# Memory read: sums of squares and gate logits computed in 32-column strips, gates divided on the output

### What does this kernel compute?

```python
pr = jnp.einsum('bnD,hDd->bhnd', h, W_real)
pi = jnp.einsum('bnD,hDd->bhnd', h, W_imag)
pr, pi = _normalize(pr, pi)                 # divided by sqrt(sum of squares)
...
raw = (1.0 - p)[..., None] * (ov_re * ov_re + ov_im * ov_im) + p[..., None] / d
attn = raw / (raw.sum(axis=-1, keepdims=True) + 1e-08)
out_h = jnp.einsum('bhns,hsD->bhnD', attn, values)
gates = jax.nn.softmax(concat @ gate_w.T + gate_b, axis=-1)
combined = jnp.einsum('bhnD,bnh->bnD', out_h, gates)
attn_out = combined @ out_w.T + out_b
h1 = h + attn_out
```

### What does the change do?

The sums of squares and the gate logits now have the constants as the weight, 32 columns wide (padded with zeros), and the 128x128 data as the moving side, 32 columns at a time, each block into its own 32 partitions of PSUM. VectorE turns each 32x32 block with a transpose. The factor `1 - p` is inverted once, ahead of the loop. The gates' exponentials are taken with a per-token bias and a sum in the same ScalarE instruction; they are applied undivided, and the output of the mix is scaled by the reciprocal of the sum. The output bias is added in the first loop.

```diff
-    VO, VG = sb("vo", [P, 4, D]), sb("vg", [P, 4, QH])
+    VO, VG = sb("vo", [P, 4, D]), sb("vg", [P, 4, 32])
+    inverse_rest, lengths, scores = sb("inverse_rest", [P, T, QH]), sb("lengths", [P, 2, 32]), sb("gate_scores", [P, 2, 32])
...
+            pool.memset(VG[:, :, :], 0.0).then_inc(cleared.sem, 1)
+            pool.wait_ge(cleared.sem, cleared.after(1))
             pool.memset(xt[C:C + 1, :, :], 1.0).then_inc(ones_ready.sem, 1)
 
-            pool.wait_ge(x_turned.sem, x_turned.after(T))
+            def add_bias(t):
+                pool.wait_ge(x_turned.sem, x_turned.after(t + 1))
+                pool.tensor_tensor(H1[:, t, :], H1[:, t, :], w["ob"][:, :], ALU.add).then_inc(biased.sem, 1)
 
             def add_squares(t):
                 pool.wait_ge(overlap_ready.sem, overlap_ready.after(t + 1))
@@ -2327,15 +2332,13 @@
                 pool.tensor_tensor(AT[:, t % 3, :, :], ov[:, :, 0, :], ov[:, :, 1, :], ALU.add).then_inc(summed.sem, 1)
 
             def gate(t):
-                pool.wait_ge(gates_ready.sem, gates_ready.after(t + 1))
+                pool.wait_ge(gates_exped.sem, gates_exped.after(t + 1))
                 if t >= 2:
                     pool.wait_ge(gated_turned.sem, gated_turned.after(t - 1))
                 pool.tensor_tensor(GA[:, t % 2, :, :], AT[:, t % 3, :, :], wide(gt[:, t % 2, :]), ALU.mult).then_inc(gated_ready.sem, 1)
 
-            def add_bias(t):
-                pool.tensor_tensor(H1[:, t, :], H1[:, t, :], w["ob"][:, :], ALU.add).then_inc(biased.sem, 1)
-
-            in_stages(k, (1, add_squares), (3, gate), (0, add_bias))
+            in_stages(k, (0, add_bias))
+            in_stages(k, (1, add_squares), (3, gate))
...
-                    pe.matmul(ps[:, 3, 2 * g:2 * g + 2], SQ[:, t % 2, g, :], w["pair"][:, :], start=True, stop=True)
+                    for b in range(P // 32):
+                        rows = slice(32 * b, 32 * b + 32)
+                        pe.matmul(ps[rows, 3, 0:32], w["pick"][:, g, :], SQ[:, t % 2, g, rows], start=(g == 0), stop=(g == NG - 1))
...
-                    pe.wait_ge(logits_shifted.sem, logits_shifted.after(t))
+                    pe.wait_ge(scores_turned.sem, scores_turned.after(t))
                 for n in range(4):
-                    last = pe.matmul(ps[:, 5, 0:QH], ATT[:, t % 2, n, :], VG[:, n, :], start=(n == 0), stop=(n == 3))
+                    for b in range(P // 32):
+                        rows = slice(32 * b, 32 * b + 32)
+                        last = pe.matmul(ps[rows, 5, 0:32], VG[:, n, :], ATT[:, t % 2, n, rows], start=(n == 0), stop=(n == 3))
...
             def exps(t):
                 act.wait_ge(logits_shifted.sem, logits_shifted.after(t + 1))
-                act.activation(gt[:, t % 2, :], gt[:, t % 2, :], ACT.Exp).then_inc(gates_exped.sem, 1)
+                m = t % 2
+                if t >= 4:
+
+                    act.wait_ge(mix_added.sem, mix_added.after(t - 3))
+                act.activation(gt[:, m, :], gt[:, m, :], ACT.Exp, bias=lowest[:, m:m + 1], scale=-1.0,
+                               accum_out=total[:, t % 4:t % 4 + 1]).then_inc(gates_exped.sem, 1)
...
-            dve.tensor_scalar(one_minus_p[:, :, :], p_share[:, :, :], -1.0, 1.0, ALU.mult, ALU.add)
+            link(dve.tensor_scalar(one_minus_p[:, :, :], p_share[:, :, :], -1.0, 1.0, ALU.mult, ALU.add))
+            dve.reciprocal(inverse_rest[:, :, :], one_minus_p[:, :, :])
+            dve.tensor_scalar(w["gb"][:, :], w["gb"][:, :], -1.0, None, ALU.mult)
...
-                n2 = ps[:, 3, 0:QH].rearrange("p (g j) -> p j g", j=2)
-                dve.tensor_scalar(a.rearrange("p (j g) -> p j g", j=2), n2, 1e-24, None, ALU.max).then_inc(alpha_ready.sem, 1)
+                dve.transpose(lengths[:, t % 2, :], ps[:, 3, 0:32]).then_inc(alpha_ready.sem, 1)
                 dve.wait_ge(alpha_ready.sem, alpha_ready.after(t + 1))
+                link(dve.scalar_tensor_tensor(a, lengths[:, t % 2, 0:QH], 1e-24, inverse_rest[:, t, :], ALU.max, ALU.mult))
                 link(dve.reciprocal(a, a))
-                link(dve.tensor_tensor(a, a, one_minus_p[:, t, :], ALU.mult))
...
             def shift(t):
+
                 m = t % 2
+                x = gt[:, m, :]
                 dve.wait_ge(logits_in.sem, logits_in.after(t + 1))
-                link(dve.tensor_tensor(gt[:, m, :], ps[:, 5, 0:QH], w["gb"][:, :], ALU.add))
-                link(dve.tensor_reduce(st[:, m:m + 1], gt[:, m, :], AX.X, ALU.max))
-                dve.tensor_scalar(gt[:, m, :], gt[:, m, :], st[:, m:m + 1], None, ALU.subtract).then_inc(logits_shifted.sem, 1)
-
-            def gates(t):
-                m = t % 2
+                dve.transpose(scores[:, m, :], ps[:, 5, 0:32]).then_inc(scores_turned.sem, 1)
+                dve.wait_ge(scores_turned.sem, scores_turned.after(t + 1))
+                if t >= 2:
+                    dve.wait_ge(gated_ready.sem, gated_ready.after(t - 1))
+                link(dve.tensor_tensor(x, w["gb"][:, :], scores[:, m, 0:QH], ALU.subtract))
+                dve.tensor_reduce(lowest[:, m:m + 1], x, AX.X, ALU.min).then_inc(logits_shifted.sem, 1)
+
+            def share(t):
+
+                s = total[:, t % 4:t % 4 + 1]
                 dve.wait_ge(gates_exped.sem, gates_exped.after(t + 1))
-                link(dve.tensor_reduce(st[:, m:m + 1], gt[:, m, :], AX.X, ALU.add))
-                link(dve.reciprocal(st[:, m:m + 1], st[:, m:m + 1]))
-                dve.tensor_scalar(gt[:, m, :], gt[:, m, :], st[:, m:m + 1], None, ALU.mult).then_inc(gates_ready.sem, 1)
+                link(dve.reciprocal(s, s))
 
             def add(t):
                 dve.wait_ge(mix_in.sem, mix_in.after(t + 1))
                 dve.wait_ge(biased.sem, biased.after(t + 1))
-                dve.tensor_tensor(H1[:, t, :], H1[:, t, :], ps[:, 7, 0:D], ALU.add).then_inc(mix_added.sem, 1)
+                dve.scalar_tensor_tensor(H1[:, t, :], ps[:, 7, 0:D], total[:, t % 4:t % 4 + 1], H1[:, t, :], ALU.mult, ALU.add).then_inc(mix_added.sem, 1)
 
             k.dve.start()
-            in_stages(k, (2, attend), (1, alpha), (3, shift), (5, add), (3, gates))
+            in_stages(k, (2, attend), (1, alpha), (3, shift), (5, add), (4, share))
...
-    a["a2_pair"] = (np.arange(P)[:, None] // 64 == np.arange(2)[None]).astype(np.float32)
+    own_head = np.arange(P)[:, None, None] // 64 * 4 + np.arange(4)[None, :, None]
+    a["a2_pick"] = (np.arange(32)[None, None] == own_head).astype(np.float32)
```

More of the change, by code:

```diff
@@ L2301, in memory_read @@
     al, rs, pr = sb("alpha", [P, 2, QH]), sb("row_sum", [P, 2, QH]), sb("p_part", [P, 2, QH])
-    gt, st = sb("gates", [P, 2, QH]), sb("gate_stat", [P, 2])
+    gt, lowest, total = sb("gates", [P, 2, QH]), sb("gate_lowest", [P, 2]), sb("gate_total", [P, 4])
     proj_in, proj_ready = k.count("m_proj_in"), k.count("m_proj_ready")
@@ L2307, in memory_read @@
     logits_in, logits_shifted, gates_exped = k.count("m_logits_in"), k.count("m_logits_shifted"), k.count("m_gates_exped")
-    gates_ready, gated_ready = k.count("m_gates_ready"), k.count("m_gated_ready")
+    gated_ready, cleared, scores_turned = k.count("m_gated_ready"), k.count("m_gate_columns_cleared"), k.count("m_scores_turned")
     gated_turned, gated_t_ready = k.count("m_gated_turned"), k.count("m_gated_t_ready")
@@ L2445, in _ @@
             gates = ps[:, 4, 0:64].rearrange("p (n j g) -> p n j g", n=4, j=2)
+            act.wait_ge(cleared.sem, cleared.after(1))
             for j in range(2):
-                act.copy(VG[64 * j:64 * j + 64, :, :], gates[64 * j:64 * j + 64, :, j, :])
+                act.copy(VG[64 * j:64 * j + 64, :, 0:QH], gates[64 * j:64 * j + 64, :, j, :])
             def spread_x(t):
@@ L2577, in add @@
                 dve.wait_ge(biased.sem, biased.after(t + 1))
-                dve.tensor_tensor(H1[:, t, :], H1[:, t, :], ps[:, 7, 0:D], ALU.add).then_inc(mix_added.sem, 1)
+                dve.scalar_tensor_tensor(H1[:, t, :], ps[:, 7, 0:D], total[:, t % 4:t % 4 + 1], H1[:, t, :], ALU.mult, ALU.add).then_inc(mix_added.sem, 1)
             k.dve.start()
-            in_stages(k, (2, attend), (1, alpha), (3, shift), (5, add), (3, gates))
+            in_stages(k, (2, attend), (1, alpha), (3, shift), (5, add), (4, share))
             k.dve.end()
     norm.finished()
-    for s in (ones_ready, mri_ready, p_in, p_ready, slots_squared, norm2_ready, norm_ready, slots_ready, slots_turned, folded):
+    for s in (ones_ready, cleared, mri_ready, p_in, p_ready, slots_squared, norm2_ready, norm_ready, slots_ready, slots_turned, folded):
         s.passed(1)
@@ L2589, in memory_read @@
     for s in (proj_in, proj_ready, overlap_in, overlap_ready, alpha_ready, summed, attn_ready, attn_turned, attn_t_ready, logits_in,
-              logits_shifted, gates_exped, gates_ready, gated_ready, gated_turned, gated_t_ready, mix_in, mix_added, biased):
+              scores_turned, logits_shifted, gates_exped, gated_ready, gated_turned, gated_t_ready, mix_in, mix_added, biased):
```

(2 more changed lines are left out.)

### What did one profiled run look like?

The page is one execution under the profiler, slowest core; times in us unless marked ns, Lnnn a source line. Parts: engine busy times, 40 slices in busy tenths (PEclk is TensorE's granted clock), DMA queues, the critical chain, the costliest instruction groups (busy, mean ns, idle before and its releaser), DMA issues. The chain is left out here.

```text
span 1308.4 us, 23749 instructions; the slowest of 8 cores (1288.0 to 1308.4 us)
## 1 busy us (share of the span) xinstructions
PE 955.0 (73%) x9292; PEld 791.5 (60%) x9292; DVE 795.8 (61%) x2157; ACT 414.8 (32%) x935; POOL 275.4 (21%) x287
## 2 busy tenths in 40 slices
PE   3167775481499916887788789997788997984639
PEld 1035554271499914666566479996655887964527
DVE  1563789865043326999489749984837864116763
ACT  1143765421122201343322155443226433221011
POOL 0011444422300046544100104441311310000000
PEclk9666876585699956889799699998767785975557
DMA  7206000004300093000000000000000007000000
GB/s 191 67 7 172 1 2 1 1 26 180 109 22 22 20 213 92 12 2 3 1 1 1 1 1 2 2 1 1 1 1 1 1 1 228 1 1 3 5 1 7
DMA packets 23079, 45.88 MB, mean 35 GB/s; under 512 B 7506, under 2 KB 18759, under 8 KB 22167
## 3 DMA queue, kind: packets, MB, share of 16 engines
q1 hardware_dynamic: 21432, 41.21, 11.5%
q0 software_dynamic: 1536, 3.15, 0.8%
HBM read 37.27 MB, written 7.08 MB: 34 GB/s over the span
## 5 line engine op out<-in xcount | busy, mean ns | idle before, releaser
L2018 DVE STREAM_TRANSPOSE a_probs_blocks<-a_scores 32x384 f32<-32x384 f32 x128 | 72.9, 569 | 9.0 <-POOL a_scores L1898 7.5
L635 PE MATMUL psum<-f_xt_slot,f_slot_w 97*128 97x128 f32 (+1 forms) x552 | 67.4, 279 | 0.0
L635 PEld LDWEIGHTS psum<-f_xt_slot,f_slot_w 97*128 97x128 f32 (+1 forms) x552 | 65.4, 195 | 0.5 <-ACT f_xt_slot L666 0.5
L1915 PE MATMUL psum<-a_w,a_xt 97*128 97x384 f32 (+3 forms) x128 | 48.1, 535 | 8.9 <-DVE a_probs_blocks L2052 8.0
L701 DVE TENSOR_TENSOR f_y<-psum,f0b_w 128x192 f32<-128x192 f32 x23 | 8.2, 358 | 67.6 <-PE psum L647 67.6
L647 PE MATMUL psum<-f_slot_w,f_hidden 128*128 128x192 f32 x276 | 48.5, 326 | 0.0
L881 DVE BATCH_NORM_STATS2 bn_stats<-residual 128x6 f32<-128x192 f32 x100 | 35.9, 360 | 19.5 <-POOL residual L1174 16.4
L366 PE MATMUL psum<-f_xt,f_w 97*128 97x256 f32 (+1 forms) x168 | 47.2, 435 | 0.5 <-PEq L1073 0.5
L1926 PE MATMUL psum<-identity,a_qn 128*128 128x128 f32 x96 | 20.4, 370 | 36.1 <-POOL a_qn L1888 36.1
L1915 PEld LDWEIGHTS psum<-a_w,a_xt 96*128 96x128 f32 (+1 forms) x128 | 29.5, 250 | 26.8 <-issue 21.3
L1224 PE MATMUL psum<-a_w,a_xt 97*128 97x384 f32 (+3 forms) x128 | 45.2, 508 | 0.0
(11 more groups left out here) (511 smaller groups left out, 2601.5 us busy)
## 6 DMA issues: line engine op xcount, KB each, us to landing
f0a_w<-in_f0a_w SPq DMA_DIRECT2D x1, 5376.0 KB, 25.2
f0b_w<-in_f0b_w SPq DMA_DIRECT2D x1, 5376.0 KB, 17.4
tok_x<-in_tok_x SPq DMA_DIRECT2D x4, 896.0 KB, 11.5
f_w<-in_f_w SPq DMA_DIRECT2D x1, 3584.0 KB
f2late_w<-in_f2late_w SPq DMA_DIRECT2D x1, 3072.0 KB, 12.2
routed_x<-zeros SPq DMA_DIRECT2D x1, 2208.0 KB, 8.6
routed_y<-f_y SPq DMA_DIRECT2D x23, 96.0 KB, 1.6
f_x_sorted<-routed_x SPq DMA_DIRECT2D x2, 768.0 KB, 7.2
```

Source lines behind the costliest of these rows:

```text
L635: last = pe.matmul(ps[:, 2 + 2 * (s % 2) + f // HALF, f % HALF * P:(f % HALF + 1) * P], w1s[0:r, s % RING, c, f * P:(f + 1) * P], XT[0:r, ...
L1915: last = pe.matmul(ps[:, bank, 0:cols.stop - cols.start], xt[0:r, c, t * P:(t + 1) * P], w["w"][0:r, c, cols], start=(c == 0), stop=(c == ...
L2018: last = dve.transpose(PT[out_rows, t % 2, :, rows], SC[rows, t % 3, :, 32 * c:32 * c + 32])
```

### What were the times without the change?

| what | value |
|---|---|
| time, median of 3 runs | 1301.02 us (1293.2 to 1303.1) |
| profiled execution, own time | 1310.16 us |
| its span on the slowest core | 1308.4 us |
| PE busy in the span | 955.0 us (73%) |
| DVE busy | 795.8 us (61%) |
| ACT busy | 414.8 us (32%) |
| POOL busy | 275.4 us (21%) |
| granted TensorE clock, mean of the slowest core | 0.773 |

### Did it help?

Faster: a run takes 1.1% less time than it did.

| what | before | after |
|---|---|---|
| median | 1301.02 us (1292.59 to 1307.69, 11 runs) | 1288.86 us (1280.02 to 1342.21, 11 runs) |
| ratio | | 0.9885, 95% interval 0.9848 to 0.9923 |
| span of the slowest core in the trace | 1308.4 us | 1279.3 us |
| TensorE busy in that span | 955.0 us | 917.5 us |

The changed kernel is faster by 1.15%, by the interval 0.8 to 1.5%, 10 to 20 us. (The changed kernel's highest times are runs with one die at a lower clock; the ratio leaves them out.) The two spans differ by 29 us, more than the interval allows; 13 of them lie behind the memory read, in code that the change doesn't touch (412.60 us from its end to the end of the program before, 399.65 us after, at granted clocks of 0.70 and 0.75).

A forecast was written before the change was run, and what follows sets the result against it. TensorE was taken to bound the memory read's steady part. Saving 0.3 us per burst, 0.6 to 0.7 us per tile over 16 tiles, gave 10 to 11 us, hence 1290 us, range 1279 to 1304 us.

The forecast's parts named there:

- TensorE bounds the second loop of the memory read: Steady part of the memory read: TensorE is the limit, busy all 40.00 us, VectorE 36.21 us; one tile takes 6.93 us.
- the two bursts of narrow products are 1.8 of its 6.93 us per tile: Memory read, per tile: sums of squares 0.88 us, gate logits about 0.9 us, products of 2 and 8 columns awaiting weights.
- A burst of 32 strip records costs 18 ns each: Both bursts in the memory read: about 18 ns per record, 0.58 us per burst, 0.3 us saved on each.
- bound of 0.9 us: Both bursts: if a load costs by its columns, 512 in either form, a burst stays at 0.9 us.
- 16 tiles gain: Memory read: 0.6 to 0.7 us saved per tile on 16 tiles, 10 to 11 us in all.
- VectorE must follow: Memory read: VectorE needs 6.3 us per tile before, some 5.6 to 5.9 us after, so doesn't bind above 6 us.
- the 0.76 us taken off for a subtraction: VectorE's work per tile in the memory read: the change removes a subtraction of 0.76 us.
- The bias addition on GpSimd blocks VectorE: Memory read: the bias addition on GpSimd blocked VectorE, which loses this with the change; no separate size given.
- The drain gets about 1 us shorter: End of the memory read: the drain of the last tile gets about 1 us shorter.
- bias additions in the first loop may cost that: First loop: bias additions there may give back the drain's gain of about 1 us.
- The rival: Both bursts: strips at 56 ns per record, 1.8 us per burst, 29 us more, 1330 us; slower by over 1%: 0.12.

### Why was the prediction right, and what in it was wrong?

The time was forecast as 1290 us (1279 to 1304) and is 1288.86 us. The mechanism held: in the second loop of the memory read a tile takes 6.02 us in place of 6.93, because each of two bursts of narrow products holds TensorE for 0.38 us in place of about 0.9, and because VectorE was relieved enough to follow. Two terms of the sum were mis-sized, one too small and one too large, and partly cancel, and a gain of VectorE's relief in the filling of the loop was left out; that the sum came within 2 us of the median is to that extent luck.

*TensorE bounds the second loop of the memory read, and the two bursts of narrow products are 1.8 of its 6.93 us per tile.* Right. With everything of the change but the strips, VectorE's busy time fell from 36.2 to 23.6 us in 40, and a tile still took 6.93 us.

*A burst of 32 strip records costs 18 ns each, 0.58 us, between 12.5 ns (many 32x32 products elsewhere in the kernel before) and a bound of 0.9 us if loads cost by their columns; 0.6 to 0.7 us saved per tile.* The saving was sized too small. A burst takes 0.38 us, 12 ns per record, the pace of those 32x32 products; a tile takes 6.02 us, 0.91 us less. The bound of 0.9 us isn't imaginary: with the same records ordered strip by strip a burst took 0.83 us and a tile 6.91 us. What decides is that neighbouring records go to different strips.

*16 tiles gain.* Too many. The pipeline runs at the full pace from the seventh projection on. In the traces the first six intervals take 30.6 us before and 29.5 us after, since TensorE waits there for ScalarE and VectorE, in the changed kernel for 1.1 to 1.4 us at a time. Nine intervals at 0.91 us are 8.2 us; with 1.1 us from the filling the projections fall by 9.3 us. Forecast were 10 to 11: a gain per tile that was too small, times too many tiles.

*VectorE must follow, needs 5.6 to 5.9 us and doesn't bind.* Right in its number (5.62 us busy per tile, of which 1.1 us is one operation held up beside GpSimd), though not in its working: the 0.76 us taken off for a subtraction was itself mostly such a wait, since the same line took 0.23 us in other tiles of the trace before. That it doesn't bind is likely but not shown (see the end of this section). This is the condition on which the shorter tile hangs, which the text said in passing. The strips alone made the kernel slower, 1302.47 us, ratio 1.0041 (1.0008 to 1.0074), at 7.20 us per tile: TensorE's bursts were as short, and it then waited 1.10 us per tile at the end of a chain that begins on VectorE. The paces per tile add up:

| in the kernel | us per tile | first to last projection, us |
|---|---|---|
| before | 6.93 | 94.7 |
| strips alone | 7.20 | 97.9 |
| strips, bias moved | 6.86 | 94.4 |
| strips, gates undivided | 6.40 | 89.2 |
| the whole change | 6.02 | 85.4 |
| the change without strips | 6.93 | 92.8 |
| the change, strip by strip | 6.91 | 94.1 |

With strips, moving the bias gives 0.34 or 0.38 us per tile, leaving the gates undivided 0.80 or 0.84 us (with it go the sum in ScalarE's exponential and the factor `1 - p` inverted ahead of the loop). So the main cause of the shorter tile is neither part by itself: the strips take 0.91 us from TensorE, and the other parts take 1.2 us from VectorE's chain, which at 7.20 us would otherwise have set the pace.

*What the forecast left out: relief of VectorE pays without any strip.* Without the strips the first six intervals took 28.8 us in place of 30.6 and the drain 23.7 us in place of 26.7, 4.9 us of the stage together; the whole change brings 10.6 us. In the time of the whole program the two are not told apart: 1287.45 us and a ratio of 0.9925 (0.9883 to 0.9966) without the strips, 1288.86 us and 0.9885 (0.9848 to 0.9923) with them. What the strips add is read from the stage alone.

*The bias addition on GpSimd blocks VectorE.* Right: put back, it stretched a VectorE operation of 0.17 us to 0.51 us, and the tile by 0.38 us. The Trainium skill's page "GPSIMD Engine Reference", section "1. Specifications", says that GpSimd shares its SBUF interfaces with VectorE, with contention for VectorE instructions in a mode of two ports or with two SBUF inputs. The traces agree: operations of 0.17 us with two such inputs took up to 1.25 us beside GpSimd, while a reduction of 128x512 with one input kept its 0.69 us beside it.

*The drain gets about 1 us shorter, and bias additions in the first loop may cost that.* The drain got 1.3 us shorter. No cost of the first loop is seen: the way into the second loop was 27.7 to 28.9 us before and 27.7 to 29.5 us after.

*The rival: strips with 128 rows of weight at 56 ns per record, 1330 us.* It fell at 12 ns. The 56 ns came from products elsewhere in the kernel before with 128 moving columns per record, four times those of the change.

The measured gain of the slowest core, 15 us with an interval of 10 to 20, lies above the 10.6 us of the stage, though the interval holds that. A part of the rest may be the clock. In the drain of this loop TensorE's granted clock fell on every core before and after, on most for a part of it (0.83 over ten microseconds). In the two traces of the kernel before it stayed low longer on 4 of 16 cores, and the drain then took 30.5 to 33.2 us instead of 26.7; in the one trace of the changed kernel no drain took over 26.2 us. The drain's end on two cores of the kernel before, on one of the changed, and on one of the kernel without the strips (stretches by engine, granted clock third from the end):

```profile
875.00:885.00 10.00, 7.41 (x33) 6.63 (x33) 6.40 (x26) 2.55 (x6) 2.08 (x2) 0.66 0.00 1
885.00:898.00 13.00, 11.34 (x37) 9.85 (x37) 2.00 (x9) 1.38 (x3) 1.04 (x1) 0.50 0.00 0
```

```profile
880.00:890.00 10.00, 7.49 (x42) 6.86 (x43) 6.83 (x29) 2.62 (x7) 2.08 (x2) 0.83 0.00 1
890.00:897.00 7.00, 4.64 (x28) 3.83 (x27) 1.78 (x8) 1.64 (x4) 1.04 (x1) 1.00 0.00 0
```

```profile
864.00:874.00 10.00, 6.97 (x96) 6.12 (x96) 6.51 (x26) 3.31 (x10) 2.54 (x3) 0.83 0.01 3
874.00:880.00 6.00, 3.79 (x22) 3.02 (x20) 1.24 (x6) 1.24 (x3) 0.59 (x1) 1.00 0.00 0
```

```profile
876.00:886.00 10.00, 8.17 (x59) 7.39 (x57) 5.08 (x20) 3.67 (x11) 4.17 (x4) 1.00 0.00 1
```

The first core ended the loop at a granted clock of 0.50, the 1.2 GHz level, the next two at 1.00, with TensorE about equally busy ahead of it (7.41, 7.49 and 6.97 us of 10). In the last the clock never fell in the drain, on any of its eight cores, with TensorE busy 8.17 us; that may be a part of its shorter drain. No run isolates this, and the rest stays open. Open is also which engine sets the 6.02 us now: TensorE waits for no other engine there, and VectorE has hardly a gap either. That a tile of the strips alone, less TensorE's wait, takes 7.20 - 1.10 = 6.10 us speaks for TensorE; no run separates the two.

### What carries over to other kernels?

Where a burst of narrow products waits for 128x128 weight loads, make the narrow constants the weight and go round the four column strips; the order of the strips is what makes it fast. Before taking time from the engine that is busy all the time, ask what the next one needs per tile: here it had 36.2 of 40 us booked, and without relief the faster bursts made the kernel slower, by 0.1 to 0.7%. A pipeline's gain per tile counts only for the tiles at full pace, here 9 of 15 intervals.

### What did the runs show of the hardware?

- Weight loads of 128x32 that go to four strips in turn are issued every 12 ns, though one lasts 112 ns in the trace; four in a row to the same strip, 26 ns each.
- Between transposes with 128x128 weights and the first product in strips lie 0.1 us more than between two kinds of 128x128 products, shown as 0.17 us of "issue" ahead of the load. Between 64x128 products and strips nothing of the kind is seen (819.00 to 820.10 us, as long as before).
- A fill of one row of 4096 numbers on GpSimd can hold VectorE too. An operation on 128x16 numbers took 3.50 us beside the fill in the kernel before and ended with it, and 0.19 us in the changed one, where it came ahead of it. There the fill held a later operation of the same kind instead (128x192 numbers, 1.44 us in place of 0.37), while a reciprocal and a reduction beside it kept their 0.25 and 0.36 us:

```profile
745.25 3.51 POOL L2316 MEMSET a_xt<- 1x4096 f32 x1 [11.06 <-POOLq L1399]
745.29 3.50 DVE L858 TENSOR_SCALAR rstd<-mean_var 128x16 f32<-128x16 f32 x1 [0.31 <-PEq L1399]
```

```profile
740.32 0.19 DVE L858 TENSOR_SCALAR rstd<-mean_var 128x16 f32<-128x16 f32 x1 [0.31 <-PEq L1399]
740.54 3.51 POOL L2319 MEMSET a_xt<- 1x4096 f32 x1
```
